# Nine dummy products instead of eleven ahead of the first key product, in a two-layer cross-attention kernel on 8 cores

## The chip, the cores and the metric

The kernel runs on all 8 cores of one Trainium2 chip. Each core does the same program on its own eighth of the batch, and the cores exchange nothing. The time of a run is the device time of the slowest core, in microseconds (us).

## What is computed

The reference applies two layers to `x` (32 x 64 tokens of 128 features) with a context `ctx_768` (32 x 64 tokens of 96 features). Layer 0 is a cross attention of 16 heads of 64 and a feed-forward net with ternary weights. Layer 1 is a cross attention of the same shape and a gated mixture of 8 experts of which each token takes two. Every block reads a layer norm of `x` and adds its result to `x`:

```python
x = x + xattn(layernorm(x), ctx, L0_Wq, L0_Wk, L0_Wv, L0_Wo, L0_bo)
x = x + ffn(layernorm(x), W1, b1, W2, b2)            # ternary(W1), gelu, ternary(W2)
x = x + xattn(layernorm(x), ctx, L1_Wq, L1_Wk, L1_Wv, L1_Wo, L1_bo)
x = x + experts(layernorm(x), Wg, bg, We, be)        # softmax gate, the best 2 of 8
```

The part around the change is the start of layer 0: the keys `context @ Wk` of all heads, and the queries `layernorm(x) @ Wq`.

## The kernel before

A core has 4 sequences, so 256 tokens and 256 context rows. The tokens form two tiles of 128 (`t` is 0 or 1). All weights, the context and the tokens are loaded once and stay on the chip. Two loads decide the start: SyncE's queue issues the context with the first half of layer 0's key weights first (`ctx_keys_sb`, L242, 288 KB, semaphore `ld_ctx_keys`), and ScalarE's queue issues the tokens (`x_res`, L649, 128 KB). All other loads stand behind the first one on SyncE's queue, in the order in which they are needed.

Every engine's order of work is written out by hand. TensorE follows the list from `keys(0, 0)` on: two groups of key products (L298), each of two products in the source, the two transposes of the normed tokens (L315), then the query products (L323), the scores (L337), and so on to the end. Each float32 product appears in the trace as two matmuls. So `keys(0, 0)` and `keys(0, 1)` are 8 matmuls of 256 columns in the trace.

Ahead of the list stand the dummy products. `keep_busy` (L272 to L275) multiplies a column of ones (`one16`, bfloat16, broadcast to 128 x 128 and to 128 x 512) into a PSUM bank that nobody reads, and the call before the list does this `WARM_UP` times into bank 7. TensorE works its instructions in order. So a dummy that has not been issued keeps `keys(0, 0)` waiting even if its data have landed:

```python
pe.wait_ge(one16_ready, 1)
keep_busy(bank[BANKS - 1], WARM_UP)
pe.wait_ge(ident_ready, 2)
keys(0, 0)
keys(0, 1)
turn_normed(0, 0)
turn_normed(0, 1)
queries(0, 0, 0)
```

`keys` waits for `ld_ctx_keys`. GpSimd's first real work, the copies into `c_swap` (L748), waits for the same semaphore, so the start of that copy shows when this load has landed. The second input of the start is the layer norm of the tokens: VectorE takes the moments (L798), GpSimd the inverse root (`ln_rs`, L731), and VectorE writes `xn` (L818) for each tile. The transposes L315 wait for these, ScalarE moves the first transpose out (`xnT`, L555), and the first query product needs that.

Of the kernel before, what the change touches and what calls it, by code (L numbers as in the profile page):

```python
# [7 lines left out]
def xattn_ffn_two_layers(nc, x, ctx_keys, wq, wk, wv, wo, w1, w2, we, small, out):  # L8
# [29 lines left out]
    BANKS, BANK = 8, 512  # L38
    SCALE = float(DH) ** -0.5
    EPS = 1e-5  # L40
    WARM_UP = 11

    es = ExitStack()
    with es:
# [218 lines left out]
        def _(pe):  # L263
# [8 lines left out]
            def keep_busy(dst, products):  # L272
                for n in range(products):
                    pe.matmul(dst[:, :], one16[:, :].to_broadcast([P, P]), one16[:, :].to_broadcast([P, BANK]),  # L274
                              start=True, stop=True)  # L275
# [175 lines left out]
# [3 lines that stand above are left out]
# [663 lines left out]
```

## Time and profile before

| | us |
|---|---|
| median of 3 runs | 68.36 (68.24 to 68.58) |
| the profiled execution: its time | 68.28 |
| its span on the slowest core (core 2) | 66.5 |
| spans of the 8 cores | 65.2 to 66.5 |
| TensorE busy in that span | 62.3 (94%) |
| VectorE, ScalarE, GpSimd busy | 44.5, 35.3, 18.1 |

The span runs from the first to the last instruction of a core. The profiled execution's time is 1.78 us above its longest span. In the rows, PE is the matmul side of TensorE, PEld its weight loads, DVE VectorE, ACT ScalarE and POOL GpSimd. L274 is the dummy product, L298 a key product, L315 a transpose of normed tokens, L323 a query product. A row of a timeline merges neighbouring instructions of one kind and gives the start, the time to the end of the last of them, and how many they are. The busy digits say little about the start, where the dummies count as busy too.

### The profile page before, as it was taken

To read this page: it belongs to the slowest core of one execution; us is meant where nothing else is said; L and a number is where in the kernel's file an instruction comes from. 1 tells how busy PE (TensorE), PEld (TensorE's weight loads), DVE (VectorE), ACT (ScalarE), POOL (GpSimd) and SP (SyncE) were. 2 spreads that over 40 slices of the span, in tenths; PEclk is the share of its full clock that TensorE was granted. 3 is DMA by queue.
4 is the path that set the end of the run, shared out by engine and by line. 5 is a ranking of instruction groups with operands and counts; after the bars stand their busy time and mean duration, and the time that the engine had idled before them with its cause. 6 is when DMAs were issued, how large, how long until landed. Compare 5 with 4: busy or idle time off the path is not lost.

```text
span 66.5 us, 2029 instructions; the slowest of 8 cores (65.2 to 66.5 us)
## 1 busy us (share of the span) xinstructions
PE 62.3 (94%) x823; PEld 48.5 (73%) x823; DVE 44.5 (67%) x139; ACT 35.3 (53%) x84; POOL 18.1 (27%) x42
## 2 busy tenths in 40 slices
PE   4999899999999999899999999999999999999930
PEld 1337598989564898787698988785589797586920
DVE  0017702997999699999653388987989658584610
ACT  3500250772768693658436768985771461697110
POOL 5117300006074252801425050066056030300000
PEclk9999999999999999999999999999999999999999
DMA  0698998999997100000000000000000000000002
GB/s 0 162 268 253 328 268 228 245 251 219 254 357 281 47 0 0 15 0 0 0 0 0 0 0 10 5 0 0 0 10 0 0 10 0 0 0 0 0 0 79
DMA packets 2296, 5.47 MB, mean 82 GB/s; under 512 B 272, under 2 KB 656, under 8 KB 2288
## 3 DMA queue, kind: packets, MB, share of 16 engines
q1 hardware_dynamic: 2144, 5.22, 28.5%
q8 instruction: 6, 0.10, 0.6%
q10 hardware_dynamic: 144, 0.13, 0.6%
q14 instruction: 2, 0.02, 0.1%
HBM read 5.22 MB, written 0.13 MB: 80 GB/s over the span
## 4 chain that ended last, share of the span: by engine, by line
PE 87%; DVE 6%; issue 2%; ACT 1%; POOL 0%; POOLq 0%
PE bank L323 11%; PE bank L298 11%; PE bank L309 11%; PE bank L374 9%; PE bank L274 7%; PE bank L337 7%; PE bank L418 5%; PE bank L361 5%; PE bank L347 4%; PE bank L434 4%; PE bank L383 3%; PE bank L392 3%; DVE tern_gt L874 2%; PE bank L315 2%; DVE oT L557 1%
## 5 line engine op out<-in xcount | busy, mean ns | idle before, releaser
L613 POOL TENSOR_TENSOR probs<-probs,row_inv 128x512 f32<-128x512 f32 x8 | 8.5, 1058 | 20.8 <-DVE row_inv L847 20.8
L323 PEld LDWEIGHTS bank<-xnT,wq_sb 128*128 128x128 f32 x64 | 7.9, 192 | 1.2 <-issue 1.0
L828 DVE TENSOR_REDUCE row_max<-bank 128x4 f32<-128x256 f32 x16 | 6.0, 417 | 4.0 <-PE bank L337 4.0
L323 PE MATMUL bank<-xnT,wq_sb 128*128 128x128 f32 x64 | 8.3, 278 | 0.3 <-ACT xnT L555 0.3
L374 PE MATMUL bank<-wo_sb,oT 128*128 128x128 f32 x64 | 8.4, 280 | 0.2 <-DVE oT L557 0.2
L731 POOL TENSOR_TENSOR ln_rs<-ln_ve,neg_half 128x1 f32<-128x1 f32 x8 | 4.8, 597 | 12.0 <-DVE ln_ve L804 12.0
L374 PEld LDWEIGHTS bank<-wo_sb,oT 128*128 128x128 f32 x64 | 7.6, 192 | 0.5 <-DVE oT L557 0.3
L622 ACT ACTIVATE probs<-probs 128x512 f32<-128x512 f32 x8 | 5.0, 627 | 3.1 <-DVE probs L834 3.1
L361 PEld LDWEIGHTS bank<-pT,v 64*64 64x64 f32 x256 | 4.5, 134 | 2.2 <-issue 1.9
L555 ACT ACTIVATE xnT<-bank 128x128 f32<-128x128 f32 x6 | 1.7, 277 | 8.1 <-PE bank L315 8.0
L555 ACT ACTIVATE pT<-bank 128x512 f32<-128x512 f32 x7 | 4.1, 598 | 3.5 <-PE bank L347 3.4
L834 DVE TENSOR_TENSOR probs<-bank,row_max 128x256 f32<-128x256 f32 x16 | 5.8, 403 | 0.0
L274 PE MATMUL bank<-one 128*128 128x512 bf16 x11 | 4.9, 632 | 0.9 <-POOL one L755 0.9
L841 DVE TENSOR_REDUCE row_sum<-probs 128x8 f32<-128x512 f32 x8 | 5.4, 680 | 0.3
L361 PE MATMUL bank<-pT,v 64*64 64x64 f32 x256 | 5.3, 223 | 0.1
L337 PEld LDWEIGHTS bank<-kT,qT 64*64 64x64 f32 x256 | 4.3, 134 | 1.4 <-issue 0.8
L555 ACT ACTIVATE qT<-bank 128x512 f32<-128x512 f32 x7 | 4.1, 592 | 1.9 <-PE bank L323 1.9
L337 PE MATMUL bank<-kT,qT 64*64 64x64 f32 x256 | 5.1, 223 | 0.0
L798 DVE BATCH_NORM_STATS2 ln_st<-x_res 128x6 f32<-128x128 f32 x8 | 2.3, 293 | 4.0 <-DMA x_res<-in_x 3.8
L555 ACT ACTIVATE oT<-bank 128x256 f32<-128x256 f32 x12 | 4.0, 380 | 1.5 <-PE bank L361 1.3
L347 PE MATMUL bank<-ident,probs 128*128 128x128 f32 x32 | 4.8, 277 | 0.0
L555 ACT ACTIVATE kT<-bank 128x512 f32<-128x512 f32 x6 | 3.5, 596 | 2.1 <-PE bank L298 2.1
(97 smaller groups left out, 111.6 us busy)
## 6 DMA issues: line engine op xcount, KB each, us to landing
wo_sb<-in_L_xattn_Wo SPq DMA_DIRECT2D x2, 512.0 KB, 13.9
wv_sb<-in_L_xattn_Wv SPq DMA_DIRECT2D x2, 384.0 KB, 11.2
wq_sb<-in_L_xattn_Wq SPq DMA_DIRECT2D x2, 256.0 KB, 5.8
w_in<-in_L_ffn_W SPq DMA_DIRECT2D x2, 256.0 KB, 6.3
wq_sb<-in_L_xattn_Wq SPq DMA_DIRECT2D x1, 512.0 KB, 14.0
we_sb<-in_L_ffn_We SPq DMA_DIRECT2D x1, 512.0 KB, 16.1
wk_next<-in_L_xattn_Wk SPq DMA_DIRECT2D x1, 384.0 KB, 10.7
ctx_keys_sb<-in_ctx_keys SPq DMA_DIRECT2D x1, 288.0 KB, 3.9
```

Source lines behind the costliest of these rows:

```text
L274: pe.matmul(dst[:, :], one16[:, :].to_broadcast([P, P]), one16[:, :].to_broadcast([P, BANK]), start=True, stop=True)
L298: last = pe.matmul(dst[:, n * TOKENS:(n + 1) * TOKENS], w, cT[:, :], start=True, stop=True)
L309: finish(pe.matmul(dst[:, :].rearrange("k (j d) -> k j d", j=HP), keys_of, w[:, p, :, :], start=True, stop=True), "v", l, t, p)
L323: last = pe.matmul(dst[:, n * P:(n + 1) * P], wq_sb[l][:, j * P:(j + 1) * P], xnT[2 * l][:, t, :], start=True, stop=True)
L337: last = pe.matmul(dst[a][b * NQ:(b + 1) * NQ, n * NK:(n + 1) * NK], qT[t][p * DH:(p + 1) * DH, j, b * NQ:(b + 1) * NQ], kT[l][p * DH:(p + ...
L347: last = pe.transpose(dst[:, n * P:(n + 1) * P], probs[t][:, i * HALF + n, :, :], ident[:, :])
L361: last = pe.matmul(dst[b][p * DH:(p + 1) * DH, n * NQ:(n + 1) * NQ], v[l][a * NK:(a + 1) * NK, t, p, j, :], pT[t][a * NK:(a + 1) * NK, j, ...
L374: last = pe.matmul(dst[:, 0:D], oT[t][:, j, :], wo_sb[l][:, j, :], start=(j == 0), stop=(j == HP - 1))
L555: engine.activation(dst, src, ACT.Copy).then_inc(free(*name), 1)
L613: engine.tensor_tensor(e, e, r.unsqueeze(2).to_broadcast([P, 2 * HALF, NK]), ALU.mult).then_inc(probs_ready[i][t], 1)
L828: dve.tensor_reduce(row_max[:, l, t, i, a, :], src[a], axis=AX.X, op=ALU.max).then_inc(max_ready[i][t], 1)
L834: dve.tensor_tensor(probs[t][:, i * HALF:(i + 1) * HALF, a, :], src[a], row_max[:, l, t, i, a, :].unsqueeze(2).to_broadcast([P, HALF, NK]) ...
```

## The change

One constant. The dummy loop runs 9 times instead of 11. Nothing else changes on any engine, and the order of all other instructions stays the same.

```diff
     SCALE = float(DH) ** -0.5
     EPS = 1e-5
-    WARM_UP = 11
+    WARM_UP = 9
```

## Rows read from the trace of the kernel before

**Rows 1.** The profile's page: TensorE's share, busy tenths and granted clock in 40 slices.
```profile
PE 62.3 (94%) x823; PEld 48.5 (73%) x823; DVE 44.5 (67%) x139; ACT 35.3 (53%) x84; POOL 18.1 (27%) x42
...
PEclk9999999999999999999999999999999999999999
```

**Rows 2.** Spans of six of the cores, with mean granted TensorE clock.
```profile
core 1: 66.2 us, clock 1.000
core 2: 66.5 us, clock 1.000
core 3: 65.2 us, clock 1.000
core 4: 65.2 us, clock 1.000
...
core 6: 66.0 us, clock 1.000
core 7: 66.1 us, clock 1.000
```

**Rows 3.** Timeline of core 2 (slowest), 0 to 12 us: start, duration, engine, line.
```profile
0.88 4.88 PE L274 MATMUL bank<-one 128*128 128x512 bf16 x11 [0.88 <-POOL one L755]
...
4.73 0.52 POOL L748 COPY c_swap<-ctx_keys_sb 96x128 f32<-96x128 f32 x2 [2.89 <-DMA ctx_keys_sb<-in_ctx_keys]
...
5.55 2.25 PE L298 MATMUL bank<-ctx_keys_sb 96*128 96x256 f32 x8
6.16 0.34 DVE L818 TENSOR_SCALAR xn<-x_res,ln_mv,ln_rs 128x128 f32<-128x128 f32 x1
6.77 0.35 DVE L818 TENSOR_SCALAR xn<-x_res,ln_mv,ln_rs 128x128 f32<-128x128 f32 x1 [0.26 <-POOL ln_rs L731]
...
7.64 0.39 PE L315 MATMUL bank<-ident,xn 128*128 128x128 f32 x2
7.95 0.28 ACT L555 ACTIVATE xnT<-bank 128x128 f32<-128x128 f32 x1 [5.29 <-PE bank L315]
...
8.37 2.02 PE L323 MATMUL bank<-xnT,wq_sb 128*128 128x128 f32 x16 [0.35 <-ACT xnT L555]
```

**Rows 4.** The same of core 3, one of the two fastest.
```profile
0.88 4.08 PE L274 MATMUL bank<-one 128*128 128x512 bf16 x11 [0.88 <-POOL one L755]
...
4.58 1.71 PEld L298 LDWEIGHTS bank<-ctx_keys_sb 96*128 96x128 f32 x8
4.80 1.89 PE L298 MATMUL bank<-ctx_keys_sb 96*128 96x256 f32 x8
...
6.44 0.35 DVE L818 TENSOR_SCALAR xn<-x_res,ln_mv,ln_rs 128x128 f32<-128x128 f32 x1 [0.26 <-POOL ln_rs L731]
6.53 0.64 PE L315 MATMUL bank<-ident,xn 128*128 128x128 f32 x2
6.84 0.14 PEld L315 LDWEIGHTS bank<-ident,xn 128*128 128x128 f32 x1 [0.38 <-DVE xn L818]
...
7.26 2.02 PE L323 MATMUL bank<-xnT,wq_sb 128*128 128x128 f32 x16
```

**Rows 5.** The same of core 1, where the first load lands last.
```profile
5.01 0.52 POOL L748 COPY c_swap<-ctx_keys_sb 96x128 f32<-96x128 f32 x2 [3.17 <-DMA ctx_keys_sb<-in_ctx_keys]
...
7.06 0.35 DVE L818 TENSOR_SCALAR xn<-x_res,ln_mv,ln_rs 128x128 f32<-128x128 f32 x1 [0.26 <-POOL ln_rs L731]
...
7.54 0.38 PE L315 MATMUL bank<-ident,xn 128*128 128x128 f32 x2
...
8.27 2.02 PE L323 MATMUL bank<-xnT,wq_sb 128*128 128x128 f32 x16 [0.35 <-ACT xnT L555]
```

**Rows 6.** The same of core 6, where the first load lands first.
```profile
4.22 0.52 POOL L748 COPY c_swap<-ctx_keys_sb 96x128 f32<-96x128 f32 x2 [2.38 <-DMA ctx_keys_sb<-in_ctx_keys]
...
7.29 0.38 PE L315 MATMUL bank<-ident,xn 128*128 128x128 f32 x2
...
8.02 2.02 PE L323 MATMUL bank<-xnT,wq_sb 128*128 128x128 f32 x16 [0.35 <-ACT xnT L555]
```

**Rows 7.** The chain of work that ended last on core 2, its first steps: start, duration.
```profile
0.88 4.88 PE bank L274 x11
5.76 2.04 PE bank L298 x8
7.80 0.13 PE bank L315
```

## The prediction

> **What bounds the kernel now.** I read the page first. TensorE is busy for 94% of the span [rows 1], and no other engine comes near. The chain of waits starts on TensorE too: the eleven dummies, the eight key matmuls and the first transpose follow each other without a pause [rows 7]. So the dummies are part of the path that sets the end, at least on the slowest core.
>
> The spans of the cores come next. They differ by 1.3 us although the work is the same [rows 2]. The timelines tell where this comes from. The first query product starts at 8.37, 8.27, 8.02 and 7.26 us on cores 2, 1, 6 and 3 [rows 3, 5, 6, 4]. Their spans less these starts are 58.1, 57.9, 58.0 and 57.9 us. From the first query product on, all cores take the same 58.0 us within 0.15 us, so the difference between them is made before it. A microsecond gained at that point was kept to the end on core 3, which was 1.1 us ahead of core 2 there and 1.3 us at the end.
>
> Why do the cores differ at the start? On core 2 the eleven dummies take 4.88 us [rows 3]. The profile gives a lone one about 0.61 us, so the spacing is (4.88 - 0.61) / 10 = 0.427 us for 512 columns. That is one column in 0.83 ns, the 1.2 GHz level. On core 3 the eight key matmuls run from 4.80 to the transposes at 6.53, or 0.216 us each [rows 4]. That is the 2.4 GHz level. The page's clock line shows full clock in every slice [rows 1] and hides this, so the spacing has to be used. A dummy and a key matmul cost the same at either level.
>
> From the dummies' start at 0.88 to the transposes a core issues 11 + 8 = 19 such products, and the moment of the clock's rise can be worked out. At full clock 19 would take 19 x 0.216 = 4.10 us, and each slow one adds 0.427 - 0.216 = 0.211 us. Core 2 takes 7.64 - 0.88 = 6.76 us, so (6.76 - 4.10) / 0.211 = 12.6 products were slow and the clock rose at 0.88 + 12.6 x 0.427 = 6.26 us. In the same way it rose at 6.06 us on core 1, at 5.55 on core 6 and at 4.02 on core 3. The engine had been working without a break from 0.88 us in each of them. The rise is thus a moment that differs by core, and the slowest cores are those where it came latest.
>
> **The change, part by part.** Two products are removed ahead of the keys. Nothing is added, and no queue is passed: the loads and the other engines start as before. What the removal is worth depends on where the rise falls, and on what is late next.
>
> *The products.* At a spacing of 0.427 us, nine dummies end their issue at 0.88 + 9 x 0.427 = 4.72 us on a core that is still slow, where eleven ended at 5.58. The keys then start 2 x 0.427 = 0.85 us earlier. But the moment of the rise is as before, so 0.85 us more of the key work runs slowly. By 6.26 us core 2 has issued 12.6 products in either case. Of 17 instead of 19, 4.4 are left instead of 6.4. The saving is two products at full speed, 2 x 0.216 = **0.43 us**, with no wait added.
>
> The Trainium skill says in "TensorE: Matmul & The Clock Gate", Part 1, that the default state is throttled, that activity releases the throttle, and that the moment is one of time and not of a number of matmuls. By that rule the sum would be the same 0.43 us, as here; without it, with the rise two products earlier, it would be 0.85 us. The trace agrees in that the number of slow products differs by core, 12.6 against 7.4.
>
> *The next thing to be late: the load.* The keys need `ctx_keys_sb`. It landed at 4.73 us on core 2, at 5.01 on core 1 and at 4.22 on core 6 [rows 3, 5, 6]. With eleven dummies that was hidden everywhere on the slow cores. With nine it is not, as they end at 4.72. From the landing to the first key product I allow 0.25 us: the weight load starts 0.22 us ahead of the product [rows 4], and a little is added for the wait to be seen. The bounds are 0 (the load overlaps) and 0.4 us (the gap from the second `xn` to its transpose's weight load on core 3, 6.44 to 6.84, which includes the 0.35 us of the `xn` itself).
>
> Core 2: keys start at 4.98 instead of 4.72. Up to 6.26 us, 3.0 are slow, and the other 5.0 take 1.08 us, so the transposes start at 7.34 instead of 7.64: **0.30 us** saved. A wait on a slow core costs only half of itself, since the time lost was slow time.
> Core 1: keys start at 5.26; 1.87 are slow until 6.06, and 6.13 more take 1.32 us. Transposes start at 7.38 instead of 7.54: 0.16 us.
> Core 6: no wait, or hardly one (4.22 + 0.25 is below 4.72): 0.43 us.
>
> *The layer norm.* The second `xn` starts at 6.77 us on core 2. On core 3 the weight load of its transpose follows 0.40 us after that start, so on core 2 it can come at 7.17, before 7.34. It is not late on this core. On core 3 it is the bound already (the PE row's 0.64 us for two transposes has that wait in it), and core 3 gains hardly anything, which costs nothing, as it is not the slowest. On core 1 the same sum gives 7.46, before the second transpose would come.
>
> *The queries.* The 0.73 us from the first transpose to the first query product (7.64 to 8.37, and 6.53 to 7.26) do not change.
>
> *The sum.* Core 2 would end at 66.5 - 0.30 = 66.2, core 1 at 66.2 - 0.16 = 66.0, and core 2 stays the slowest. With the 1.78 us around the span, that is 68.28 - 0.30 = 67.98 us for the profiled execution. Which core has both a late rise and a late landing is drawn anew in each run, so the slowest core saves between 0.16 and 0.43 us. I take **0.35 us**, between the value of core 2 and that of a core without a wait, as the slowest core is chosen by its rise and a landing of the middle costs little. The profiled execution stands 0.08 us below the median of the runs; from that median, 68.36 - 0.35 = **68.0 us**.
>
> A measurement of this kernel can tell about 0.5%, or 0.34 us, from no change. The forecast lies on that line.
>
> **The rivals.**
> 1. *The load or the layer norm takes the place of the dummies.* If the key product follows the landing only after 0.4 us, core 2 saves 0.22 us, and a core like core 1 saves 0.1 us or less and may become the slowest. The time would be 68.15 to 68.3. For it: landings of 4.73 and 5.01 us against dummies that end at 4.72. Against it: a wait at the slow clock is charged at half.
> 2. *The clock rises later* (slower). Before, the engine had no pause between 0.88 us and its rise. Now a slow core stands idle from 4.72 us until its load has landed, for up to 0.5 us on core 1, and 96-row key products take the place of 128-row dummies. If the rise depends on this work, it comes later on exactly the cores that have it last. Each microsecond of delay costs about half a microsecond, for the queries and scores behind run at the slow level as well. From 0.7 us of delay on, the whole gain of 0.35 us is gone. The spread of the rises seen is 6.26 - 4.02 = 2.2 us; a delay of that size gives 68.36 - 0.35 + 1.1 = 69.1 us. If the slow level lasted to the scores at 10.4 us (the queries' end, 8.37 + 2.02), it would be 2.1 us more, 70.1. Against it: on core 3 the clock rose at 4.02 us, after only 3.1 us of work, so there is some slack. One core of eight that misses is enough.
>    The Trainium skill, in the table "Why this matters for your kernels" of the same page, says to keep TensorE busy continuously at the start to reach the full clock. Read strictly, an idle stretch ahead of the rise would bring the delay of this rival; no row before shows such a stretch.
> 3. *The whole 0.85 us is saved*, because the rise comes after a time of real work or earlier for another reason: 67.5 to 67.6. Nothing in the rows speaks for it.
>
> That the change does not do what it says can be left out: it is one count in one loop.
>
> **How the numbers follow.** Forecast: 0.50, of which 0.40 are faster by over 0.5% and 0.10 fall within it. Rival 1: 0.26, all within 0.5%. Rival 2: 0.18, all slower. Rival 3: 0.06, faster. Sums: faster 0.46, same 0.36, slower 0.18. The range goes from 67.7 (the saving of 0.43 us with 0.2 us of scatter, as the three runs before differ by 0.34) to 68.8 us (rival 1 whole, and the mildest part of rival 2). It leaves out rival 3 and most of rival 2. The forecast's own range is 67.8 to 68.2.
>
> **What would show it.** In the profile after: nine dummies on L274, spaced by 0.427 us on the slow cores; the key products start at the landing of `ctx_keys_sb` plus some 0.25 us on cores 1 and 2, or at 4.7 us where it has landed; and the transposes start 0.15 to 0.45 us earlier at the same moment of the rise. From the first query product to the end it is 58.0 us on each core. The prediction is wrong if the moments of the rise, worked out from the spacing, lie beyond 6.5 us on some core behind an idle stretch (rival 2), if the first query product of the slowest core does not start earlier (rival 1), or if the 58.0 us grow.

## The result and the profile after

Nine dummies take 68.08 us (median; the undisturbed executions lie between 67.74 and 68.21), eleven 68.36. The ratio is 0.9954, with a 95% interval from 0.9939 to 0.9969, so 0.31 us or 0.46% faster. In a second measurement it is 0.9955 (0.9931 to 0.9979).

One thing that the ratio leaves out belongs to the change: in 7 of 31 executions with nine (5 of 22 and 2 of 9), one core (in two of them, two cores) ran longer than the rest, by 1.6 to 3.3 us, and the time was 69.6 to 71.3 us. None of 74 executions with eleven shows this; they lie between 67.84 and 68.70 us (two more, at 76.4 and 77.1 us, are left out; what made them late is not known). The late executions undo the gain on average: all 31 executions with nine have a mean of 68.63 us, the 74 with eleven 68.31. The experiments below deal with them.

The page of the profiled execution (68.04 us, span 66.3 us on core 7) looks as before:

```profile
PE 62.0 (94%) x821; PEld 48.2 (73%) x821; DVE 44.5 (67%) x139; ACT 35.4 (53%) x84; POOL 18.1 (27%) x42
...
PEclk9999999999999999999999999999999999999999
```

The spans by core are 65.2 to 66.3 us, against 65.2 to 66.5 [rows 2]:

```profile
core 1: 65.2 us, clock 1.000
...
core 7: 66.3 us, clock 1.000
```

The timeline of core 7, the slowest (start, time, engine, line), against [rows 3]:

```profile
0.88 4.02 PE L274 MATMUL bank<-one 128*128 128x512 bf16 x9 [0.88 <-POOL one L755]
...
4.84 2.86 PE L298 MATMUL bank<-ctx_keys_sb 96*128 96x256 f32 x8
4.84 0.52 POOL L748 COPY c_swap<-ctx_keys_sb 96x128 f32<-96x128 f32 x2 [3.01 <-DMA ctx_keys_sb<-in_ctx_keys]
...
7.54 0.38 PE L315 MATMUL bank<-ident,xn 128*128 128x128 f32 x2
...
8.28 2.02 PE L323 MATMUL bank<-xnT,wq_sb 128*128 128x128 f32 x16 [0.35 <-ACT xnT L555]
```

The first key product now starts with the landing, at 4.84 us, and not at 5.55 as on core 2 before. The dummies had ended their issue at 4.72, so TensorE stood idle for 0.12 us. The eight key matmuls take 2.86 us instead of 2.25: more of them run at the slow spacing. That is how 0.71 us at the start of the keys shrinks at their end. From the first query product on, nothing has changed: 66.3 - 8.28 = 58.0 us on core 7, and 65.2 - 7.27 = 57.9 on core 1, where the clock rose early (57.9 to 58.2 on the eight cores).

Core 5 shows the case in which no wait for the load exists, since it landed at 4.34:

```profile
4.34 0.52 POOL L748 COPY c_swap<-ctx_keys_sb 96x128 f32<-96x128 f32 x2 [2.50 <-DMA ctx_keys_sb<-in_ctx_keys]
4.69 2.89 PE L298 MATMUL bank<-ctx_keys_sb 96*128 96x256 f32 x8
...
7.42 0.38 PE L315 MATMUL bank<-ident,xn 128*128 128x128 f32 x2
```

Here 9 + 8 = 17 products take 7.42 - 0.88 = 6.54 us. At full clock they would take 17 x 0.216 = 3.67, so (6.54 - 3.67) / 0.211 = 13.6 were slow, and the clock rose at 6.69 us. The clock's own record in the trace, whose first entry is the moment of the rise, gives 6.70; further down, a rise is that of this record. With eleven dummies and this rise, the transposes would come at 6.69 + 5.4 x 0.216 = 7.86 us instead of 7.42. So on a slow core without a wait, the saving is the 0.43 us of the prediction, if the rise would have come at the same moment. The saving of one core can't be measured, as each execution has its own rises. What the traces do show is that the sum holds: with the recorded rise it gives the start of the transposes within 0.02 us on all eight cores of the profile of eleven dummies, and on all eight of the profile of thirteen below.

On core 7 the record has the rise at 6.66. By the same sum eleven dummies would give 0.02 us less than 7.86, or 7.84, and the row has 7.54: 0.30 us saved, worked out in the same way. The wait took the rest.

### The profile page after: what moved, and what is told of

Its sections match the earlier page's. It is cut to its first block, busy times and chain, and to the rows that moved or that the text cites. A ratio compares the mean times of both kernels' runs of the same rounds, so it can differ in the third digit from the quotient of the medians.

```text
span 66.3 us, 2025 instructions; the slowest of 8 cores (65.2 to 66.3 us)
## 1 busy us (share of the span) xinstructions
PE 62.0 (94%) x821; PEld 48.2 (73%) x821; DVE 44.5 (67%) x139; ACT 35.4 (53%) x84; POOL 18.1 (27%) x42
## 2 busy tenths in 40 slices
DMA packets 2296, 5.47 MB, mean 83 GB/s; under 512 B 272, under 2 KB 656, under 8 KB 2288
## 3 DMA queue, kind: packets, MB, share of 16 engines
q1 hardware_dynamic: 2144, 5.22, 29.2%
HBM read 5.22 MB, written 0.13 MB: 81 GB/s over the span
## 4 chain that ended last, share of the span: by engine, by line
PE 87%; DVE 6%; issue 2%; ACT 1%; POOL 0%; POOLq 0%
PE bank L298 12%; PE bank L323 11%; PE bank L309 11%; PE bank L374 9%; PE bank L337 7%; PE bank L274 6%; PE bank L418 5%; PE bank L361 5%; PE bank L347 4%; PE bank L434 4%; PE bank L383 3%; PE bank L392 3%; DVE tern_gt L874 2%; PE bank L315 2%; DVE oT L557 1%
## 5 line engine op out<-in xcount | busy, mean ns | idle before, releaser
L274 PE MATMUL bank<-one 128*128 128x512 bf16 x9 | 4.0, 631 | 0.9 <-POOL one L755 0.9
## 6 DMA issues: line engine op xcount, KB each, us to landing
wo_sb<-in_L_xattn_Wo SPq DMA_DIRECT2D x2, 512.0 KB, 13.6
```

## The experiments

The theory: each dummy taken away saves one product at the full rate on a core whose clock rises late, as long as the keys follow at once; the rise has its moment. The main rival: an idle stretch ahead of the keys puts the rise off. Each ratio is to eleven dummies on the same chip, with its 95% interval. The experiments ran on two chips, and eleven dummies take 69.28 us on the one (seven, none, ten at first, thirteen) and 68.3 on the other (all others), so ratios from different chips can't be compared closely.

### The number of dummies

```diff
-    WARM_UP = 11
+    WARM_UP = 7
```

The others have 8, 0, 10 and 13 in its place.

Seven:

> Seven dummy products. They end at 0.88 + 7 x 0.427 = 3.87 us on a slow core, ahead of nearly every landing (3.97 to 5.08 us seen). Theory (the dummies only take slow slots away from the keys, and the rise keeps its moment): the keys start at the landing on every core, and the slowest core gains 0.0 to 0.1 us more than with nine; ratio to eleven 0.994 to 0.996, rises still between 3.9 and 6.8 us. Rival (the idle stretch before the keys puts the rise off): some core rises later than 6.8 us, or its first query product comes later than 8.5 us; ratio 1.00 or more.

Measured: 71.24 us, ratio 1.0251 (1.0175 to 1.0327), as the rival says. Core 5 of that execution, TensorE's timeline:

```profile
0.88 3.17 PE L274 MATMUL bank<-one 128*128 128x512 bf16 x7 [0.88 <-POOL one L755]
4.98 3.75 PE L298 MATMUL bank<-ctx_keys_sb 96*128 96x256 f32 x8 [0.94 <-DMA ctx_keys_sb<-in_ctx_keys]
8.53 0.64 PE L315 MATMUL bank<-ident,xn 128*128 128x128 f32 x2
9.41 3.76 PE L323 MATMUL bank<-xnT,wq_sb 128*128 128x128 f32 x16 [0.24 <-ACT xnT L555]
```

And core 4 of the same:

```profile
4.26 2.62 PE L298 MATMUL bank<-ctx_keys_sb 96*128 96x256 f32 x8 [0.21 <-DMA ctx_keys_sb<-in_ctx_keys]
...
7.44 2.02 PE L323 MATMUL bank<-xnT,wq_sb 128*128 128x128 f32 x16 [0.35 <-ACT xnT L555]
```

On both, all seven dummies ran slowly (3.17 us) and their issue ended at 3.87 us. On core 4 the load landed at 4.26, and the clock rose at 5.58 us. On core 5 the load landed at 4.98, and all eight key matmuls and all sixteen query matmuls ran slowly: the query row takes 3.76 us where it takes 2.02 on core 4. The record has this core's rise at 13.3 us. The four cores with such a late rise (8.6 to 13.3 us) had stood idle for 0.90 to 1.34 us. Of the other four, cores 0 and 4 stood idle for 0.37 and 0.39 us and rose at 4.45 and 5.58 us; on the last two the clock had risen before their stretch ended.

Eight:

> Eight dummy products, which end at 4.30 us on a slow core. Theory (an idle stretch, or too little work ahead of the keys, puts the rise off): with seven, four of eight cores rose at 8.6 to 13.3 us; eight lies between nine and seven, so one to three cores rise after 8 us, and the median of the slowest core lies above eleven, ratio 1.00 to 1.025. Rival (seven was peculiar and the load alone is the bound): 0.994 to 0.996 and no rise after 7 us.

Measured: 71.08 us, 1.0409 (1.0383 to 1.0434), above the range that was expected. That eight has a worse ratio than seven comes from the two chips: the times are 71.08 and 71.24 us. In the profiled execution one core of eight was enough, core 6 with a span of 69.2 us; the others have 65.4 to 65.8. Its rows:

```profile
0.88 3.60 PE L274 MATMUL bank<-one 128*128 128x512 bf16 x8 [0.88 <-POOL one L755]
4.84 3.75 PE L298 MATMUL bank<-ctx_keys_sb 96*128 96x256 f32 x8 [0.36 <-DMA ctx_keys_sb<-in_ctx_keys]
...
9.26 3.75 PE L323 MATMUL bank<-xnT,wq_sb 128*128 128x128 f32 x16 [0.24 <-ACT xnT L555]
12.95 0.94 PE L337 MATMUL bank<-kT,qT 64*64 64x64 f32 x32
```

Its eight dummies end their issue at 0.88 + 8 x 0.427 = 4.30 us, so the idle stretch is 4.84 - 4.30 = 0.54 us; the row's 0.36 counts from the modelled end of the last one. Four other cores of this execution (1 to 4) also stood idle ahead of their keys, for 0.33 to 0.88 us by their rows, but their clock had risen before, at 3.6 to 4.2 us, and their spans are 65.4 to 65.8 us. So what costs is a stretch ahead of the rise.

All six executions lie between 70.9 and 71.3 us. Eight is over the edge in each of these six, nine in about one of four.

The idle stretch is not the whole account. Core 6's clock rose 8.7 us after its keys had begun, and with no dummies six of eight cores (below) rose 8.5 to 9.2 us after theirs, while on the cores that start with eleven dummies the rise came 3.1 to 5.4 us after the start of the work. What draws it out so far is not shown; a second short idle stretch, the 0.24 us ahead of the first query product, may be part of it.

None:

> No dummy products at all; TensorE stands idle until its first load lands at 4.0 to 5.1 us. Theory in its bare form (the rise keeps its moment whatever the engine does): the same as with seven, ratio 0.994 to 0.996. Rival (the rise needs work ahead of it): all eight key matmuls run at 0.427 us on most cores, the rise comes after 7 us, and part of the queries is slow too; first query product at 8.9 us or later, ratio 1.01 to 1.04.

Measured: 71.93 us, 1.0395 (1.0336 to 1.0454), with first query products at 8.64 to 9.28 us, on the rival's side. The bare form of the theory, a rise at its own moment whatever the engine does, is refuted. All eight key matmuls were slow on every core (3.75 us), and the rises came at 8.6 to 13.5 us.

Ten, first on a chip on which the clock was disturbed:

> Ten dummy products. Theory: one product at the full rate is saved, 0.216 us, and no slow core waits for its load much (ten end at 5.15 us on a slow core): ratio to eleven 0.9965 to 0.998. If the gain of nine came from anything that switches on below eleven, the ratio would be that of nine, 0.995.

Measured: 1.0028 (0.9995 to 1.0061), which says nothing of the 0.2 us. A window row of core 2 shows why; it gives the stretch, its length, the busy times, and the granted clock:

```profile
16.10:31.00 14.90, 14.90 (x190) 11.38 (x191) 12.60 (x33) 8.83 (x19) 5.52 (x7) 0.81 0.29 105
```

For 15 us the granted clock was 0.81. One thing in this measurement counts nevertheless: one of its 12 executions took 71.54 us, with core 1 at a span of 69.7 us and a clock of 1.000, and the other cores at 66.0 to 66.9. That looks like the late executions with nine, but it was not profiled. None of the 23 with eleven on that chip is over 69.86 us.

Ten was repeated on the other chip:

> Ten dummy products, repeated because the first measurement was disturbed on its chip (clock of 0.81 for 5 to 15 us on all cores). Expected as before: one product at the full rate saved, 0.2 us, ratio 0.9965 to 0.998, and no rise after 7 us, since ten end at 5.15 us, behind every landing seen. If even ten sometimes misses, single executions lie at 69.7 or 71.3 us.

Measured: 68.17 us, 0.9979 (0.9959 to 0.9998). One product at the full rate would be 0.9968, inside the interval. All 12 executions lie between 67.90 and 68.41 us, none with a late core, although the record has rises up to 6.9 us in the profiled one. With the first measurement, one of 24 executions with ten had a late core. The expectation was wrong in one thing: ten end at 5.15 us, and in this profile the load landed at 5.18, 5.22 and 5.47 us on three cores.

Thirteen, on the disturbed chip:

> Thirteen dummy products. Theory: two products at the full rate are added on every core, none of them hidden: +0.43 us, ratio to eleven 1.0055 to 1.007, first query product of the slowest core near 8.8 us. If each dummy cost its slow duration, +0.85 us, 1.0125. If the dummies were hidden behind the loads, 1.000.

Measured: 69.92 us, 1.0092 (1.0047 to 1.0136). It holds both the price at the full rate (0.43 of 69.28 us, 1.0062) and the one at the slow rate (0.85, 1.0123), and excludes that dummies are free. The first query product of core 1 came at 9.11 us and not near 8.8, with a rise at 6.9. Its profile decides between the two prices: on each of the eight cores the transposes start where the recorded rise and the full rate behind it put them, within 0.02 us.

### Nine once more

> The changed kernel once more, beside eleven on the same chip. If nine saves two products at the full rate less half the wait for the load: ratio 0.995 to 0.996. If its gain holds only as long as no core misses the rise, single executions show a core whose clock rises after 8 us and which ends 1.7 us or more after the others.

Measured: 0.9955 (0.9931 to 0.9979), and two of nine executions at 69.7 and 71.2 us. The second half of the expectation holds too: the gain is there and so is the occasional late core. The profiled execution was one without it (rises up to 6.1 us), so that the late cores of nine are cores with a late rise is inferred, from the profiles with eight and seven, and not seen. The times agree with it: the long core has a span of 69.3 to 69.5 us, near core 6 of eight dummies (69.2). In the two executions of 69.6 and 69.7 us it has 67.8 and 67.9, which no profile explains.

### Is it the idle stretch, or the number of dummies?

```diff
 pe.wait_ge(one16_ready, 1)
+pe.wait_ge(gate_set, 1)
 keep_busy(bank[BANKS - 1], WARM_UP)
```

With seven dummies:

> Seven dummy products that start about 1 us later (TensorE first waits for a constant that GpSimd sets at 1.8 us), so that they end at about 4.9 us and hardly any idle stretch lies ahead of the keys. The same number of dummies, the same landing. If the idle stretch is what puts the rise off with seven: rises between 4.9 and 8 us on all cores, first query products at 9.0 us or earlier, a ratio to eleven of 1.00 to 1.01. If it is the number of dummies (the work done) that counts: rises of 8.6 to 13.3 us on about half of the cores as with seven, and a ratio of 1.02 or more.

Measured: 68.62 us, 1.0034 (1.0013 to 1.0055), against 1.0251 for seven dummies that start early (on the other chip) and 1.0409 for eight that start early (on this one). The slowest core of the profiled execution, core 2:

```profile
1.98 3.15 PE L274 MATMUL bank<-one 128*128 128x512 bf16 x7 [1.98 <-POOL g_exp L765]
4.92 3.21 PE L298 MATMUL bank<-ctx_keys_sb 96*128 96x256 f32 x8
...
8.70 2.02 PE L323 MATMUL bank<-xnT,wq_sb 128*128 128x128 f32 x16 [0.35 <-ACT xnT L556]
```

The number of dummies is the same as in dummies7, TensorE has done less by any time, and its keys start at about the same time. Yet about six of eight key matmuls are slow and not all, the queries run at the full rate, and the latest rise is at 7.6 us instead of 13.3. What differs is that no idle stretch lies between the dummies and the keys. Eight early dummies are more work on the same chip and were late in each execution, so neither the number of dummies nor the chip explains it: the idle stretch ahead of the rise is the cause of most of what seven and eight cost. Two of ten executions still took 71.6 us; what made them late stays open, as neither was profiled. These dummies end at 1.98 + 7 x 0.427 = 4.97 us, and landings up to 5.47 us occur, so an idle stretch is not excluded there.

With nine:

> Nine dummy products that start about 1 us later and end at about 5.8 us, with no idle stretch. If the rise follows the start of uninterrupted work (by a phase that differs by core): rises about 1 us later than with eleven for those cores that had just enough work before, so 4.9 to 8 us, and the keys start 0.2 us later than with eleven; slowest core 0.2 to 0.6 us later than eleven, ratio 1.003 to 1.009. If the rise has its moment whatever is done before: 4.0 to 6.9 us as with eleven, and ratio 0.998 to 1.003.

Measured: 68.99 us, 1.0086 (1.0056 to 1.0115), with rises from 5.0 to 8.0 us and a first query product at 9.33 us on the slowest core. With eleven dummies the rises were at 4.0 to 6.3 us, and with ten and thirteen up to 6.9. So a start of uninterrupted work that is 1.1 us later moves the whole spread of the rises by about that much. In these runs the rise follows the start of uninterrupted work, by an offset that differs by core and execution, which is the first of the two ways.

### Closing or avoiding the stretch

```diff
 keep_busy(bank[BANKS - 1], WARM_UP)
+pe.matmul(bank[BANKS - 1][:, 0:BANK // 2], one16[:, :].to_broadcast([P, P]),
+          one16[:, :].to_broadcast([P, BANK // 2]), start=True, stop=True)
```

> Nine dummy products and one of half the columns. They end at 4.93 us on a slow core and close most of the idle stretch. If the stretch is what puts the rise off, the single executions at 69.7 and 71.3 us become rarer than with nine (7 of 31 there), at a price of half a product at the full rate, 0.1 us: ratio to eleven 0.9965 to 0.998.

Measured: 68.09 us, 0.9965 (0.9946 to 0.9985), as expected, and one of 12 executions at 69.8 us. Against 7 of 31 that is fewer, but the counts are too small to show it.

```diff
-sp.dma_start(ctx_keys_sb[:, :], ctx_keys).then_inc(ld_ctx_keys, 16)
+first = TOKENS + 2 * P
+sp.dma_start(ctx_keys_sb[:, 0:first], ctx_keys[:, 0:first]).then_inc(ld_ctx_keys, 16)
+sp.dma_start(ctx_keys_sb[:, first:], ctx_keys[:, first:]).then_inc(ld_k0_mid, 16)
```

`keys(0, 1)` waits for the second part. (The semaphore and this wait are not printed here; by them, a line of this kernel stands three further down, L301 for L298.)

> Nine dummy products, and the first load split: the context with the first quarter of the keys (192 KB instead of 288), the second quarter behind it. If the first part lands 0.3 us or more earlier, no slow core waits for it, the slowest core gains up to 0.1 us over nine, no execution has a late rise: ratio 0.993 to 0.996. If the split only moves the wait to the second part (half as many bytes to a packet), the keys stop in the middle: ratio 0.996 or more, with late rises as before.

Measured: 0.9982 (0.9953 to 1.0012), the median at 68.12 us, all 12 executions between 67.68 and 68.60. The first part landed at 4.10 to 4.72 us on the eight cores, so waits are gone from nearly all of them and no late core was seen. The expected extra gain did not come: neither side of the expectation fits well, and why it is not faster stays open. The traces hold one hint. The split puts one more load ahead of the query weights on the queue, and in the profile with eight dummies below, the first query product waits for `wq_sb` on cores 0, 2 and 7 (idle for 0.74 us on core 0, where 0.35 is usual). No profile with the whole load has such a wait.

The same with eight dummies:

> The split load with eight dummy products, which end at 4.30 us. If the first part lands at 3.9 us at the median, few cores stand idle and most executions keep their rises before 7 us: ratio 0.992 to 0.996, against 1.041 for eight with the whole load. If the landing hardly moves, it is as bad as eight: 1.02 to 1.04.

Measured: 0.9953 (0.9928 to 0.9978) without the late executions; 3 of 13 took 70.8 to 71.0 us, and a fourth 68.8, with a core at 67.0. The profile is of one of the three. Core 4, with a span of 69.0 us and a rise at 13.2, is the one whose first part landed last, at 4.70 us, behind dummies that ended at 4.30:

```profile
4.70 3.75 PE L301 MATMUL bank<-ctx_keys_sb 96*128 96x256 f32 x8 [0.22 <-DMA ctx_keys_sb<-in_ctx_keys]
```

With the whole load, eight dummies were late in each of six executions. An earlier landing (3.6 to 4.7 us in this profile, 4.1 to 5.0 in that of the whole load) brought this down to 3 of 13. That is a second, independent sign that the stretch is the cause. Core 7 of the same execution is late in another way: it has a span of 67.1 us with a rise at 3.8, and a pause of 1.85 us ahead of L364 at 22.7 us for which the profile shows no wait. So not every late core is one with a late rise.

## Why the prediction came out as it did

- **What bounds the start** was read rightly: dummies, keys, transposes, queries on TensorE, and 57.9 to 58.3 us from the first query product to the end, on each core of the profiles with nine, ten and eleven dummies, the whole load and an undisturbed clock.
- **The products** were priced rightly, at the full rate and not at their own 0.427 us: ten dummies saved 0.14 us (up to 0.28 by the interval) where 0.22 was expected, nine saved 0.31, and the transposes with eleven and thirteen dummies start where this price puts them.
- **The wait for the load** was mis-sized. I allowed 0.25 us from the landing to the first key product. It was nothing: on core 7 both the copy and the key matmul start at 4.84 us. The low end of my bounds was the right one. In its place came a smaller cost that I had left out. Eight slow products behind an idle stretch take longer than their spacing: 8.53 - 4.98 = 3.55 us to the transposes (core 5 of seven dummies), and 8 x 0.427 is 3.42. The two errors partly cancel, which is luck: with my allowance core 7, landing at 4.84 us, would have saved 0.25 us, and it saved 0.30.
- **The sum** was 0.35 us, and 0.31 was measured, with an interval from 0.21 to 0.42 us. So the difference of 0.04 needs no cause.
- **Rival 1** (the load takes the dummies' place) is true in part, as the 0.12 us of wait on core 7 show, but it did not eat the gain. **Rival 3** (the whole 0.85 us) is excluded, as the interval ends at 0.42 us.
- **Rival 2** (a later rise) is where the prediction failed in size. The mechanism was named rightly: an idle stretch ahead of the rise, on one core of eight. I gave it 69.1 to 70.1 us and let it decide the whole median. It comes at 69.6 to 71.3 us, because the slow level lasts through the queries and into the scores, and it comes in some executions only: 7 of 31 with nine, 6 of 6 with eight. The price of half a microsecond for each microsecond of delay was right: with eight dummies core 6 rose 7.2 us after core 0 and was 3.4 us longer. What was too small is the delay. My upper bound of 2.1 us more took the scores at 10.4 us, where they start at the full rate; at the slow rate they start at 13 us, so the bound moves away as one approaches it. A median hides what happens in fewer than half of the executions, so it came out near the forecast although this rival is at work. The mean tells another story, 68.63 us with nine and 68.31 with eleven. With ten it is 68.15 in the 12 executions on the undisturbed chip, but the other 12 have one late one, so that ten is better than eleven is not shown.
- **The sign of being wrong** that I had set, a rise beyond 6.5 us behind an idle stretch, did appear, at 6.67 and 6.70 us on cores 7 and 6 behind stretches of 0.12 and 0.11 us. It was drawn too tight: core 5 rose at 6.70 without a stretch, and so did cores with ten and thirteen dummies at 6.9.
- **The Trainium skill**, in the table "Why this matters for your kernels" of "TensorE: Matmul & The Clock Gate", says to keep TensorE busy continuously to reach the full clock. The runs agree: seven dummies with no idle stretch give 1.0034, seven and eight with one 1.0251 and 1.0409.

## What to carry to other kernels

A warm-up has to end just behind the landing of the data that it waits for, in the slowest case and not in the middle one (here landings reach 5.47 us; eleven dummies end at 5.58, ten at 5.15): each product too many costs one at the full rate (0.2 us here), each one too few can cost 3 us on any core, and the slowest of eight cores is the time. Look at single executions and at every core's span, since a median can be better while one execution in four is much worse. When the profile shows full clock throughout, measure the spacing of equal matmuls to see at which level they ran.

## What the runs showed of the hardware that I had not expected

- The clock line and the means by core show 1.00 from the start, also where the spacing of 0.427 us says that the engine runs at the 1.2 GHz level; the time before the rise is simply not in them.
- An idle stretch of 0.54 us ahead of the rise was enough to keep a core at the slow level up to 13 us (eight dummies, core 6), and one of 0.40 us up to 13.2 us (eight with the split load, core 4). Stretches of 0.37 and 0.39 us did no harm with seven dummies (cores 0 and 4), nor did one of 0.50 us behind nine and a half, ahead of a rise at 6.1 us (core 0). So these runs give no length from which on a stretch does harm.
- On one chip the granted clock fell to 0.81 for 5 to 15 us on the cores of both dies, from about 15 us on (ten dummies), and eleven dummies took 69.28 us there against 68.3 on the other chip.
